# Moving the latent split, the first tokens, GpSimd's row sends and the tail loads in a gated attention + mixture-of-experts block

## The edit

It has four parts. (1) At step 7 of a group, ScalarE rounds the latents before the four exponentials of that step instead of after them, and VectorE takes their remainder and copies the transposed tokens ahead of the reciprocal, the remainders and the next row maximum instead of behind them. (2) In the set-up, the first group's tokens are transposed without waiting for the small gate load, VectorE takes the four remainders of A in a row, and the work for the second group's tokens comes later (its transpose after the first scores, into `sc_bank[1]`). (3) GpSimd does all four hidden remainders of an expert first, and then sends all five row blocks of the expert before; the wait for earlier sends moves with them. (4) In the tail, the loads of the second choice and half of the late loads are issued from ScalarE's queue, with semaphores of their own, and three of the four adds of the second choice move from VectorE to GpSimd, behind its last sends.

The declarations of the semaphores are left out.

```diff
@@ -310,6 +311,16 @@
 
         block = ctx.enter_context(nc.Block())
 
+
+        def pick(eng, k):
+            for r in range(4):
+                row = k * N + r * 512
+                eng.dma_start(y_pick[:, k, 4 * r:4 * r + 4], y_tokens[row:row + 512, :].rearrange(
+                    "(c p) d -> p c d", p=P)).then_inc(picked[k][r], 16)
+
+        def load_late(eng, r):
+            eng.dma_start(late[:, 4 * r:4 * r + 4], y_late[r * 512:(r + 1) * 512, :].rearrange(
+                "(c p) d -> p c d", p=P)).then_inc(late_in[r], 16)
 
         @block.sync
         def _(sp):
@@ -410,15 +421,10 @@
 
 
             sp.wait_ge(y_sent, 16 * SC * (E - 1))
-            for r in range(4):
-                for k in range(TOP_K):
-                    row = k * N + r * 512
-                    sp.dma_start(y_pick[:, k, 4 * r:4 * r + 4], y_tokens[row:row + 512, :].rearrange(
-                        "(c p) d -> p c d", p=P)).then_inc(picked[r], 16)
+            pick(sp, 0)
             sp.wait_ge(late_sent, 16 * SC)
-            for r in range(4):
-                sp.dma_start(late[:, 4 * r:4 * r + 4], y_late[r * 512:(r + 1) * 512, :].rearrange(
-                    "(c p) d -> p c d", p=P)).then_inc(late_in[r], 16)
+            for r in (0, 2):
+                load_late(sp, r)
             for r in range(4):
                 sp.wait_ge(final_done, 4 * r + 4)
                 sp.dma_start(out_flat[r * 512:(r + 1) * 512, :].rearrange("(c p) d -> p c d", p=P),
@@ -615,21 +621,26 @@
 
             def expert(e, p, number):
                 first = isinstance(e, int) and e == 0
+                for f in range(FC):
+                    hidden_rest(e, f)
                 if not first:
                     if not (isinstance(e, int) and e == 1):
                         pool.wait_ge(y_sent, (e - 1) * 16 * SC)
                     pool.sem_inc(ye_free, 1)
-                for f in range(FC):
-                    hidden_rest(e, f)
-                    if f == 0 and not first:
-                        send_piece(e - 1, 1 - p, 0)
-                if not first:
+                    send_piece(e - 1, 1 - p, 0)
                     send_piece(e - 1, 1 - p, 1)
 
             experts(expert)
             pool.wait_ge(late_empty, 16)
             send_piece(E - 1, 1, 0)
             send_piece(E - 1, 1, 1)
+
+            for r in range(3):
+                quarter = slice(4 * r, 4 * r + 4)
+                pool.wait_ge(first_part_done, 4 * r + 4)
+                pool.wait_ge(second_part_done, 4 * r + 4)
+                pool.tensor_tensor(part[:, quarter], part[:, quarter], y_pick[:, 1, quarter], ALU.add
+                                   ).then_inc(both_done, 1)
 
 
         @block.scalar
@@ -670,7 +681,6 @@
             for k in range(4):
                 ab_round(k)
             lat_round(0, 0, r_bank)
-            lat_round(1, 1, y_bank)
             for k in range(8):
                 copy_q(0, 0, k)
                 if k == 3:
@@ -679,6 +689,7 @@
             copy_wt(5)
             act.wait_ge(in_small, 48)
             act.activation(tanhs[:], gains[:], ACT.Tanh).then_inc(tanh_done, 1)
+            lat_round(1, 1, sc_bank[1])
 
             def softmax(u, i, early):
                 r = i % 2
@@ -719,9 +730,9 @@
                     u = g * HALVES + i
                     if tail and i == 3:
                         copy_xnt(g - 2)
-                    softmax(u, i, start and i < 2)
                     if ln and i == 7:
                         lat_round(g + 2, p, r_bank)
+                    softmax(u, i, start and i < 2)
                     if not (start and i < 1):
                         probs_round(u - 1, (i - 1) % 2, start and i < 3)
                     if not (start and i < 2):
@@ -799,12 +810,17 @@
             hid_round(E - 1, UNITS - 1)
             copy_yet(E - 1, 1)
 
+            act.wait_ge(y_sent, 16 * SC * (E - 1))
+            pick(act, 1)
             act.wait_ge(wts_kept, NG + 1)
             for r in range(4):
-                act.wait_ge(picked[r], 16 * TOP_K)
+                act.wait_ge(picked[1][r], 16)
                 for c in range(4 * r, 4 * r + 4):
                     act.activation(y_pick[:, 1, c], y_pick[:, 1, c], ACT.Copy, scale=wts_all[:, c, 1:2]
                                    ).then_inc(second_part_done, 1)
+            act.wait_ge(late_sent, 16 * SC)
+            for r in (1, 3):
+                load_late(act, r)
 
 
         @block.tensor
@@ -862,19 +878,19 @@
             pe.wait_ge(wt_copied, 4)
             for k in range(4):
                 combine_weights(k)
-            pe.wait_ge(in_small, 48)
-            pe.transpose(y_bank[:, 0:E], gate_sb[:], ident[0:E, 0:E]).then_inc(gate_done, 1)
             transpose_tok(0, 0, r_bank)
-            pe.wait_ge(gate_copied, 1)
-            transpose_tok(1, 1, y_bank)
             pe.wait_ge(ab_lo, 4)
             pe.wait_ge(lat_lo, 1)
             for k in range(8):
                 project(0, 0, k)
                 if k == 3:
+                    pe.wait_ge(in_small, 48)
+                    pe.wait_ge(xt_copied, 1)
+                    pe.transpose(r_bank[:, 0:E], gate_sb[:], ident[0:E, 0:E]).then_inc(gate_done, 1)
                     pe.wait_ge(in_v, 16)
-                    pe.wait_ge(lat_lo, 2)
                     transpose_w(4)
+                if k == 5:
+                    pe.wait_ge(gate_copied, 1)
                     transpose_w(5)
             pe.wait_ge(consts, 1)
             pe.wait_ge(in_wout, 16)
@@ -964,9 +980,13 @@
                 start = isinstance(g, int) and g == 0
                 for i in range(HALVES):
                     u = g * HALVES + i
+                    if start and i == 1:
+                        pe.wait_ge(xt_copied, 2)
                     scores(g, p, u, i, start and i < 2)
                     if start and i == 0:
                         pe.wait_ge(wt_copied, 6)
+                        combine_weights(4)
+                        transpose_tok(1, 1, sc_bank[1])
                     if tail and i == 3:
                         transpose_xn(g - 2, p)
                     if ln and i == 7:
@@ -977,7 +997,7 @@
                         if i == 0:
                             pe.wait_ge(lat_lo, g + 2)
                         project(g + 1, 1 - p, i)
-                    if start and i < 4:
+                    if start and 1 <= i < 4:
 
                         if i >= 2:
                             pe.wait_ge(ab_lo, 3 + i)
@@ -1170,16 +1190,12 @@
             ln_normalise(0, 0)
             for k in range(4):
                 ab_rest(k)
-                if k == 0:
-                    ln_stats(1, 1, 1)
-                if k == 1:
-                    ln_normalise(1, 1)
+            lat_rest(0, 0, r_bank)
+            copy_xt(0, 0, r_bank)
+            ln_stats(1, 1, 1)
             dve.wait_ge(gate_done, 1)
-            dve.tensor_copy(gate_t[:], y_bank[:, 0:E]).then_inc(gate_copied, 1)
-            copy_xt(0, 0, r_bank)
-            lat_rest(0, 0, r_bank)
-            copy_xt(1, 1, y_bank)
-            lat_rest(1, 1, y_bank)
+            dve.tensor_copy(gate_t[:], r_bank[:, 0:E]).then_inc(gate_copied, 1)
+            ln_normalise(1, 1)
 
             def row_max(u, i, early):
                 dve.wait_ge(s_done, u + 1)
@@ -1284,6 +1300,9 @@
                 start = isinstance(g, int) and g == 0
                 for i in range(HALVES):
                     u = g * HALVES + i
+                    if ln and i == 7:
+                        lat_rest(g + 2, p, r_bank)
+                        copy_xt(g + 2, p, r_bank)
                     row_recip(u, i)
                     if not (start and i < 1):
                         probs_rest(u - 1, i - 1)
@@ -1291,9 +1310,6 @@
                         row_max(u + 1, i + 1, start and i < 1)
                     if not (start and i < 2):
                         px_rest(u - 2, p if i >= 2 else 1 - p, (i - 2) % HALVES)
-                    if ln and i == 7:
-                        lat_rest(g + 2, p, r_bank)
-                        copy_xt(g + 2, p, r_bank)
                     if tail and i == 1:
                         token_norm(g - 2, p)
                     if start and i < 4:
@@ -1316,6 +1332,8 @@
                         place(g - 2, p)
 
             row_max(0, 0, True)
+            lat_rest(1, 1, sc_bank[1])
+            copy_xt(1, 1, sc_bank[1])
 
             schedule(dve, group)
 
@@ -1393,19 +1411,21 @@
             dve.wait_ge(late_kept, NG + 1)
             dve.tensor_tensor(wt_late[:], wts_late[:, :, 0], wts_late[:, :, 1], ALU.add).then_inc(late_weighed, 1)
             for r in range(4):
-                dve.wait_ge(picked[r], 16 * TOP_K)
+                dve.wait_ge(picked[0][r], 16)
                 for c in range(4 * r, 4 * r + 4):
                     dve.scalar_tensor_tensor(part[:, c], y_pick[:, 0, c], wts_all[:, c, 0:1], x1_all[:, c],
                                              ALU.mult, ALU.add).then_inc(first_part_done, 1)
```

(19 more changed lines are left out.)

## The program it belongs to

```python
# x: latents (32, 64, 128); ctx: context (32, 64, 128)
xn, ln_lat = layer_norm(ctx, g1, b1), layer_norm(layernorm(x), g2, b2)
q = ln_lat @ Wq
k, v = split(concat([xn, ln_lat], axis=1) @ Wkv)
w = softmax(mask(einsum('bhld,bhnd->bhln', q * s, k * s)))        # 16 heads of 64
x = x + tanh(g_xattn) * (merge_heads(einsum('bhln,bhnd->bhld', w, v)) @ Wout)

t = layernorm(x).reshape(2048, 128)
probs, eid = top_k(softmax(t @ gate_w.T), 2)                      # renormalised to sum 1
for k in range(2):                                                # capacity 320 in each choice
    disp = rows of t scattered to (expert eid[:, k], position)
    h = silu(disp @ wi_gate.T) * (disp @ wi_up.T)                 # 8 experts, F = 512
    out += where(valid, probs[:, k], 0) * (h @ wo.T)[eid, pos]
x = x + tanh(g_ffn) * out
```

## Where the time went without the edit

| | us |
|---|---|
| median of 3 runs | 451.06 |
| lowest, highest | 447.06, 451.15 |
| the profiled execution, own time | 449.29 |
| its span, first to last instruction | 447.5 |

### Its profile

How to read it: one execution, slowest core, us unless ns; L and a number is a source line. 1 busy time by engine, 2 the same in 40 slices (tenths; PEclk the granted TensorE clock), 3 DMA queues, 4 the chain that set the end, 5 groups by cost and what they waited for, 6 DMA issues and landing times.

```text
span 447.5 us, 8806 instructions
## 1 busy us (share of the span) xinstructions
PE 387.1 (87%) x2769; PEld 353.2 (79%) x2769; DVE 289.7 (65%) x806; ACT 299.1 (67%) x962; POOL 224.5 (50%) x294
## 2 busy tenths in 40 slices
PE   4699889989989989989989999896989999999820
PEld 3598669879979979978979988684889899999810
DVE  2515756658867767767767667778955565655447
ACT  3269868778778777777878777746755665566541
POOL 5413533623673573573484363454435666667640
PEclk9999989989989999999999999998799999999985
DMA  6991000003102102103003003026311111110076
GB/s 192 229 245 53 26 1 0 26 0 107 38 24 84 38 24 82 35 24 94 0 25 95 3 24 96 1 82 202 112 64 40 51 53 50 52 51 32 22 210 189
DMA packets 48293, 31.06 MB, mean 69 GB/s; under 512 B 3037, under 2 KB 45291, under 8 KB 48256
## 3 DMA queue, kind: packets, MB, share of 16 engines
q1 hardware_dynamic: 45648, 26.39, 22.1%
q0 software_dynamic: 2304, 4.20, 2.6%
q10 hardware_dynamic: 304, 0.01, 0.0%
HBM read 18.51 MB, written 12.62 MB: 70 GB/s over the span
## 4 chain that ended last, share of the span: by engine, by line
PE 51%; POOL 13%; DVE 13%; issue 12%; DMA 6%; ACT 2%; SPq 2%; POOLq 0%; DVEq 0%
PE sc L896 11%; PE pxb L815 10%; PE q L815 8%; PE yb L815 7%; PE tr L905 6%; POOL y_tokens L605 5%; DMA y_tokens<-ye,row_i 4%; DVE px L1142 3%; POOL probs L515 3%; POOL hid L595 2%; PE sc L892 2%; DVE neg_max L1188 1%; PE q L1016 1%; DMA y_pick<-y_tokens 1%; DVE ewt L1142 1%
## 5 line engine op out<-in xcount | busy, mean ns | idle before, releaser
L689 ACT ACTIVATE probs<-sc,neg_max 128x128 f32<-128x128 f32 x256 | 90.5, 366 | 41.6 <-DVE neg_max L1188 40.1
L515 POOL TENSOR_TENSOR probs<-probs,rsums 128x512 f32<-128x512 f32 x64 | 66.8, 1043 | 54.0 <-DVE rsums L1193 53.9
L896 PE MATMUL sc<-XT,q 128*128 128x128 f32 x512 | 70.3, 282 | 0.0
L815 PE MATMUL q<-lat_t,A 128*128 128x256 f32 x360 | 58.8, 301 | 11.4 <-DVE lat_t L1142 10.8
L1188 DVE TENSOR_REDUCE neg_max<-sc 128x4 f32<-128x512 f32 x64 | 44.2, 691 | 36.0 <-PE sc L896 26.5
L896 PEld LDWEIGHTS sc<-XT,q 128*128 128x128 f32 x512 | 65.9, 201 | 0.3
L815 PE MATMUL pxb<-probs_t,X 128*128 128x512 f32 x192 | 63.6, 441 | 2.5 <-DVE px L1142 2.3
L1142 DVE TENSOR_TENSOR probs_t<-tr,probs_t 128x512 fp32r<-128x512 f32 x64 | 43.9, 685 | 22.7 <-ACT probs_t L697 22.1
L815 PEld LDWEIGHTS q<-lat_t,A 128*128 128x128 f32 x360 | 48.0, 196 | 12.7 <-issue 7.9
L785 ACT ACTIVATE silu<-sc 128x320 f32<-128x320 f32 x64 | 28.0, 438 | 41.5 <-PE q L815 41.4
L815 PE MATMUL yb<-px,Bw 128*128 128x256 f32 x384 | 55.3, 285 | 0.2 <-DVE px L1142 0.2
(11 more groups left out here) (186 smaller groups left out, 743.7 us busy)
## 6 DMA issues: line engine op xcount, KB each, us to landing
x_slots<-empty SPq DMA_DIRECT2D x1, 2580.0 KB, 19.8
xe<-x_slots SPq DMA_DIRECT2D x8, 322.5 KB, 3.1
y_tokens<-empty SPq DMA_DIRECT2D x1, 2048.0 KB, 24.9
y_pick<-y_tokens SPq DMA_DIRECT2D x8, 256.0 KB, 4.9
ew_early<-in_L_ffn_wi_gate_dram SPq DMA_DIRECT2D x5, 256.0 KB, 2.7
ew_early<-in_L_ffn_wi_up_dram SPq DMA_DIRECT2D x5, 256.0 KB, 3.1
ew_early<-in_L_ffn_wo_dram SPq DMA_DIRECT2D x5, 256.0 KB, 3.6
tok<-in_ctx_dram SPq DMA_DIRECT2D x8, 128.0 KB
```

Source lines behind the costliest of these rows:

```text
L515: pool.tensor_tensor(probs[:, i % 2], probs[:, i % 2], rsums[:, i % 2].unsqueeze(2).broadcast_to((P, PAIRS, P)), ALU.mult).then_inc(norm_d ...
L689: act.activation(probs[:, r, j], sc_bank[r][:, j * P:(j + 1) * P], ACT.Exp, bias=neg_max[:, r, j:j + 1], accum_out=sums[:, r, j:j + 1]).th ...
L815: mm = pe.matmul(o, w(a), v(b), start=start and t == 0, stop=stop and t == 2, **kw)
L896: mm = pe.matmul(s[:, j], flat(q[:, p, b, h:h + 2]), XT[:, p, b], start=False, stop=j == PAIRS - 1, skip_group_check=True)
```

## Forecast, written ahead of the run

TensorE was taken to set the pace in attention and experts. Group ends 16, set-up 3, experts 5 and tail 0 sum to 24 us off 451.06: 427 us, 8 times in 10 between 419 and 439.

## Timing with the edit

Faster: a run takes 4.9% less time than it did.

The changed kernel takes 424.92 us (median of 4 runs, 422.13 to 426.82) against 449.57 us for the kernel before (median of 4 runs, 447.06 to 451.15): a ratio of 0.9505, 95% interval 0.9435 to 0.9576. The profiled execution took 426.82 us, its span 425.0 us, at a mean granted clock of 0.958.

What follows compares the result with a forecast made beforehand.

Steps and rivals of the forecast that it cites:

- The main cause: Group ends: TensorE's six waits for the latents' remainder (10.8 us) and the clock dips behind them go; 16 us counted.
- The clock term: Group ends: about five dips of the granted clock, 1.7 us for the one read, go with the waits: 8.5 us.
- What came back: Group ends: of 19.3 us for waits and dips, some returns as waits for exponentials or remainders, so 16 us count.
- The experts: Experts: seven waits for GpSimd's hidden remainder (5.9 us) go, the last expert's share is lost in the tail: 5 us.
- nine GpSimd instructions: Experts: GpSimd's four remainders and five sends nearly fill an expert after the change; within the 5 us expected there.
- The tail: After the experts: loads start over 1 us later, two queues and shared adds win this back: 0 us.
- The set-up: Before the first group: first projection starts about 4 us earlier, the later second transpose gives 1 us back: 3 us.
- The sum: Whole kernel: 16 for group ends, 3 for set-up and 5 for experts make 24 us off 451.06, or 427.

## Review

### Why the prediction was right, and where its terms were off

**The main cause.** The kernel got faster mostly because TensorE no longer waits at the group ends for the latents' remainder. With the earlier latent split alone, and nothing else changed, the kernel took 432.67 us against 446.65 (ratio 0.967), and its groups 1 to 6 the same 184.8 us as in the changed kernel, against 202.0 before. That is 17.2 of the 22.5 us between the profiled spans, and 14.0 us between the medians. The prediction counted 16 us for it.

**Why VectorE and not ScalarE.** The remainder stood in VectorE's queue behind a row maximum that needs the next group's first scores. With VectorE's half of the edit alone the kernel took 434.93 us; with ScalarE's half alone 446.62 us, no gain.

**The clock term.** The prediction took the falls of the granted clock at group ends as a result of the waits, and this is borne out: eight profiles show 24 group ends with the wait, 14 of them with a fall, and 24 without it, none with a fall. It added 8.5 us for five falls, and for the profile that it read this fits. The 17.2 us that groups 1 to 6 got shorter are about 9 us for six waits (10.8 us, less 1.6 us of longer waits for `px`) and about 8 us for five falls at about 1.6 us each. As a mean it is too high, for a fall is not certain: 14 in 24 is 3.5 falls in an execution, under 6 us, and so 15 us for the whole term, nearer to the 14.0 us between the medians. With only GpSimd's sends moved, the profile had the same six waits and one fall.

An execution with all six falls would take about 10 us more than one with none. The kernel before's runs lie as far apart (440.72 to 451.02 us), but the falls alone don't explain that: two of its runs with a mean granted clock of 0.964 and 0.963 took 440.72 and 447.45 us. The Trainium skill's "TensorE: Matmul & The Clock Gate" (What's actually happening) has the array's clock at either full or half rate, released by activity. The traces agree on the two rates: within the window of 96 to 102 us with a mean of 0.72, the kernel before's granted clock from 98 to 101 us was 0.50 (length, TensorE's busy time and matmuls, granted clock, DMA share, GB/s):

```profile
98.00:101.00 3.00, 3.00 (x13) 0.50 0.00 0
```

**What came back.** The prediction expected that part of its 19.3 us for waits and falls would return as other waits. It did: TensorE's waits for `px` went from 2.3 us in five to 3.9 us in eleven. With VectorE's half of the edit alone they stayed at 2.4 us, and waits for the probabilities grew instead.

**The experts: mis-sized, 5 us expected.** They shrank by 6.2 us in the two profiles, and by 7.7 us (102.82 to 95.14) with the sends moved alone, where both began at full clock; in the changed kernel's profile their first 6 us ran at a mean of 0.72. The wait row of the matmuls, from which the prediction took its 5.9 us, was too low. That of the weight loads for the same seven waits said 7.7 us, as much as was gained. It stands in the list of the weight loads' waits of the kernel before:

```profile
PEld pxb L815 <- POOL hid L595: 7.7, 7, 1.5
```

The Trainium skill's "Perfetto Trace Analysis" (Identifying the Most-Contended Engine) says that matmul busy time is a bad measure of how close TensorE is to roofline, because pipelined instructions look smaller in the trace, and takes the weight loads' busy time instead. That is said of busy time. For these waits, too, the weight loads' row was the one that matched the gain.

The prediction also feared that nine GpSimd instructions (four remainders, five sends) would nearly fill an expert. They fitted, just: the fifth send ended at 392.42 us and the next expert's first remainder began at 392.56 us. The end of the changed kernel's experts on GpSimd:

```profile
391.45 0.97 POOL L611 DMA_INDIRECT y_tokens<-ye,row_i  x1 [0.30 <-issue]
392.56 0.88 POOL L601 TENSOR_TENSOR hid<-hid_full,hid 128x320 fp32r<-128x320 f32 x1
...
396.51 0.88 POOL L601 TENSOR_TENSOR hid<-hid_full,hid 128x320 fp32r<-128x320 f32 x1 [0.44 <-ACT hid L786]
397.54 0.99 POOL L611 DMA_INDIRECT y_tokens<-ye,row_i  x1 [0.15 <-issue]
...
402.67 0.97 POOL L611 DMA_INDIRECT y_tokens<-ye,row_i  x1 [0.30 <-issue]
403.95 0.97 POOL L607 DMA_INDIRECT y_late<-ye,row_i  x1 [0.30 <-issue]
```

In the last expert the five sends of expert 6 (up to 402.67 us) ran straight into the last expert's own, which begin at 403.95 us.

**The tail: wrong, 0 us expected, 1.8 us longer.** The last send of expert 6 was issued 3.5 us ahead of the end of the last matmul before (428.24 us) and 1.2 us ahead of it after (403.92 us), so the loads of the sent rows, which wait for that send to land, began 2.3 us later. In the kernel before:

```profile
424.71 0.97 POOL L605 DMA_INDIRECT y_tokens<-ye,row_i  x1 [0.30 <-issue]
...
426.88 5.95 SPq L416 DMA_DIRECT2D y_pick<-y_tokens  x8
```

and in the kernel after, behind the send at 402.67 us shown above:

```profile
404.84 2.27 SPq L318 DMA_DIRECT2D y_pick<-y_tokens  x4
404.85 2.40 ACTq L318 DMA_DIRECT2D y_pick<-y_tokens  x4
```

With only the sends moved the tail was 21.6 us against 19.3, the same 2.3 us more. The prediction saw this delay, but believed that two load queues and shared adds would win it all back. The changed kernel with all loads back on SyncE's queue and all adds back on VectorE had a tail of 21.8 us, the changed kernel itself 21.1, and the kernel before 19.3: only 0.7 of about 2.5 us came back. In the times this is not resolved (423.87 us with loads and adds put back, 424.92 without that). The reason is the last part of the chain that ended last in the changed kernel (start, us, what):

```profile
409.06 5.48 DMA y_late<-ye,row_i
414.55 3.39 DMA late<-y_late
420.51 1.84 DVE part L1431 x7
```

The last sent rows land 5.5 us after the issue, among the 2 MB of loads. With loads and adds put back it was 4.8 us, from the last send to the first load of the rows:

```profile
405.66 0.97 POOL L601 DMA_INDIRECT y_late<-ye,row_i  x1 [0.30 <-issue]
...
410.41 2.01 SPq L420 DMA_DIRECT2D late<-y_late  x4
```

The two load queues and the shared adds were not tried one by one. The Trainium skill's "DMA: Bandwidth & Descriptors" (Issuing engines are not separate DMA queues) says that transfers issued from several engines share the same 16 DMA engines and that only issue time is saved. The traces agree: the issues took 2.4 instead of 6.2 us, but from the first of these loads to the first late load 9.7 us passed with two queues and 9.0 us with one.

**The set-up: 3 us expected, 1.1 in this pair of profiles.** The gain is there but varies. It has two sources that were not separated: the wait of 2.45 us for the small load, which the kernel before's timeline shows, and VectorE's work on the second group between A's remainders, which only the code shows. The first projection started 3.6 us earlier in the changed kernel, and the first scores 4.2 us. The later transpose gave back 1.5 us in step 0 where the clock stayed full, which the prediction put at 1 us. In the changed kernel's profile the first group also met a stretch at the half level (the mean from 30 to 36 us was 0.72), worth 1.7 us. With the set-up alone no window from 24 to 36 us was low, and the first twelve projections took 1.66 us, against 2.90 in the changed kernel and 2.91 in the kernel before: group 1 began at 55.8 us, against 59.0 and 60.2. Over three profiles with this part group 1 began at 57.4 us in mean, over five without it at 60.1: 2.7 us. In times alone the effect was not resolved (443.91 against 446.65 us, ratio 1.000, 0.9945 to 1.0056).

**The sum, and some luck.** 17.2 + 1.1 - 0.2 + 6.2 - 1.8 = 22.5 us between the two profiled spans, against 24 predicted. The misses of the tail and the set-up were partly made good by the experts and the group ends. The time came out at 424.92 us for 427 because two errors met. The prediction started from 451.06 us, the median of three runs, where 26 later runs of the kernel before had a median of 446.6. From 446.6 us the change gained 21.7 us and not 24.

**Left open.** What decides whether the clock falls behind a given 1.8 us wait was not found: the same waits had one fall in one profile and five in another.

### What to carry to other kernels

Look at what stands in front of a small operation in its engine's queue: one that needs the bottleneck engine's next product makes that engine wait for itself, and it can be cured by order alone. Look at a wait of TensorE in its weight loads' row as well as in its matmuls', and look at the granted clock in the windows behind it, where as much again may be lost. When sends are moved behind work to free an engine, follow the last of them into the tail, as a second load queue did not bring the landing forward here.

### What the runs showed of the hardware that was not expected

Waits of only 1.8 us on a TensorE that was otherwise busy were followed by a half-rate stretch in 14 of 24 cases. The waits of up to 1.2 us in the experts (1.5 us by the weight loads) were followed by none, in 35 cases over the five profiles that have them.

In the timeline of the changed kernel's tail, eight VectorE operations took 4.48 us, where two runs of four before them took 1.14 us each; the longest was 1.35 instead of 0.34 us. This was while GpSimd's adds ran from 411.49 to 414.02 and from 414.77 us on:

```profile
411.49 2.53 POOL L642 TENSOR_TENSOR part<-part,y_pick 128x512 f32<-128x512 f32 x2 [1.46 <-ACT y_pick L819]
412.27 4.48 DVE L1416 SCALAR_TENSOR_TENSOR part<-y_pick,wts_all,x_all 128x128 f32<-128x128 f32 x8 [0.96 <-DMA y_pick<-y_tokens]
```

With loads and adds put back, the longest of the same operations took 0.37 us. Whether GpSimd's adds or the two load queues made the difference was not separated; it cost nothing here, as VectorE's own add ended at 417.48 us and the late rows landed at 417.94.
